# Attention step of an audio tower: row maxima side by side, q and k projected in two parts, next rows normalised earlier

## The edit

On VectorE the two row maxima follow each other, and the low half of the transposed rows is taken after the split of the maxima. The normalisation of batch b+3 (in step 1 with its wait for the inverse roots) comes right behind that, then the addition of the attention's output and the statistics, and then the rotation, join and splits. On TensorE the first four of the six products of q and k are issued where all six were, and the last two after the transpose of the maxima. That transpose gets a wait for the low half of the transposed rows. On ScalarE the maxima are saved before q and k, and the high half of q is copied after the exponential of half 0.

```diff
-            def project(o, b, p, cols):
+            def project(o, b, p, cols, terms=range(len(split_terms))):
...
-            def qk(b, p):
+            def qk_of_high(b, p):
                 pe.wait_ge(xT_hi, at(b, 1))
                 pe.wait_ge(rope_done, b)
-                project(qk_ps[:, :], b, p, slice(0, 2 * C)).then_inc(qk_ready, 1)
+                project(qk_ps[:, :], b, p, slice(0, 2 * C), range(2 * CT))
+
+            def qk_of_low(b, p):
+                project(qk_ps[:, :], b, p, slice(0, 2 * C), range(2 * CT, 3 * CT)).then_inc(qk_ready, 1)
...
# TensorE, step
                 if has_front:
-                    qk(at(b, 2), p)
+                    qk_of_high(at(b, 2), p)
                 if has_conv:
                     conv(PAIRS - 1)
                 if has_out:
                     out_proj(at(b, -2))
+                if has_front:
+                    pe.wait_ge(xT_lo, at(b, 3))
                 max_t(b)
+                if has_front:
+                    qk_of_low(at(b, 2), p)
# VectorE, step
                 row_max(b, 0, at(b, 3) if has_front else NB)
-                if has_front:
-                    low_xT(n, p)
                 row_max(b, 1, 0)
                 split_max(b)
                 if has_front:
-                    rotate(n)
+                    low_xT(n, p)
+                if has_root:
+                    ve.wait_ge(first_root, ROOT_OPS)
+                if has_next:
+                    norm1(at(b, 3))
                 if has_out:
                     add_attention(o)
+                    stats(o, s_stats2)
                 if has_front:
+                    rotate(n)
                     join(n)
                     split_k(n)
                 if has_v:
                     low_v(at(b, 1), (r + 1) % 4)
-                if has_root:
-                    ve.wait_ge(first_root, ROOT_OPS)
-                if has_next:
-                    norm1(at(b, 3))
...
-                if has_out:
-                    stats(o, s_stats2)
# ScalarE, step
-                if has_front:
-                    save_qk(n)
                 if has_conv:
                     save_conv(PAIRS - 1)
                 save_mT(b)
                 if has_front:
+                    save_qk(n)
+                exp(b, 0)
+                if has_front:
                     high_q(n)
-                exp(b, 0)
                 exp(b, 1)
```

More of the change, by code:

```diff
@@ L489, in _, with qk @@
             split_terms = [(i, j, k) for i, j in ((0, 0), (0, 1), (1, 0)) for k in range(CT)]
-            def project(o, b, p, cols):
-                for n, (i, j, k) in enumerate(split_terms):
+            def project(o, b, p, cols, terms=range(len(split_terms))):
+                for n in terms:
+                    i, j, k = split_terms[n]
                     if n == 2 * CT:
                         pe.wait_ge(xT_lo, at(b, 1))
-                    x = mm(o, xT[p][:, i, k, :], wqkv[:, j, k, cols], start=n == 0, stop=n == len(split_terms) - 1)
+                    x = mm(o, xT[p][:, i, k, :], wqkv[:, j, k, cols], start=n == 0, stop=n == len(split_terms) - 1,
+                           skip_group_check=True)
                 return x
-            def qk(b, p):
+            def qk_of_high(b, p):
                 pe.wait_ge(xT_hi, at(b, 1))
                 pe.wait_ge(rope_done, b)
-                project(qk_ps[:, :], b, p, slice(0, 2 * C)).then_inc(qk_ready, 1)
+                project(qk_ps[:, :], b, p, slice(0, 2 * C), range(2 * CT))
+            def qk_of_low(b, p):
+                project(qk_ps[:, :], b, p, slice(0, 2 * C), range(2 * CT, 3 * CT)).then_inc(qk_ready, 1)
+            def qk(b, p):
+                qk_of_high(b, p)
+                qk_of_low(b, p)
             def v(b, p):
```

## What the kernel has to compute

```python
h = _L0_tok_ref(x, ...)
h = h + _L0_attn_ref(_layernorm(h), ...)
h = h + _L0_ffn_ref(_layernorm(h), ...)
# inside attention
q = concatenate([q_c, _apply_rope(q_e, cos, sin)], axis=-1)
k = concatenate([k_c, _apply_rope(k_e, cos, sin)], axis=-1)
scores = where(causal, einsum('bhqd,bhkd->bhqk', q, k) * scale, -inf)
att = softmax(scores)
y = einsum('bhqk,bhkd->bhqd', att, v) ... @ Wc
```

## The kernel as it stood

| | us |
|---|---|
| time, median of 3 runs | 453.36 (452.91 to 454.0) |
| the profiled execution's own time | 451.35 |
| its span | 449.5 |
| TensorE busy, of the span | 362.5 (81%) |
| VectorE busy | 330.8 (74%) |
| ScalarE busy | 236.4 (53%) |
| GpSimd busy | 209.9 (47%) |
| window 60 to 185 us: TensorE / VectorE / ScalarE busy | 108.64 / 103.05 / 82.08 |
| same window, granted TensorE clock | 0.97 |

### Profiler output for the unedited kernel

How to read it: one execution, slowest core, us unless ns; L and a number is a source line. 1 busy time by engine, 2 the same in 40 slices (tenths; PEclk the granted TensorE clock), 3 DMA queues, 4 the chain that set the end, 5 groups by cost and what they waited for, 6 DMA issues and landing times. The chain is left out here.

```text
span 449.5 us, 10458 instructions
## 1 busy us (share of the span) xinstructions
PE 362.5 (81%) x3932; PEld 242.0 (54%) x3932; DVE 330.8 (74%) x740; ACT 236.4 (53%) x365; POOL 209.9 (47%) x162
## 2 busy tenths in 40 slices
PE   5979698899889987672331189999999999999992
PEld 3434365566656665452220137676767676767672
DVE  0989788878887877678998256878687878757531
ACT  2735466676677666133000059494949484848530
POOL 3300655335534545089300443848484748471523
PEclk9998899999999998565555569999999999999997
DMA  8928253344235750000505111646464646463413
GB/s 273 350 48 233 56 98 65 73 67 98 58 70 77 84 80 14 13 12 1 192 1 187 48 50 33 169 116 171 112 172 114 167 117 170 111 168 79 47 13 36
DMA packets 55607, 45.46 MB, mean 101 GB/s; under 512 B 35121, under 2 KB 51506, under 8 KB 54962
## 3 DMA queue, kind: packets, MB, share of 16 engines
q1 hardware_dynamic: 49426, 36.44, 30.9%
q0 software_dynamic: 6144, 8.52, 10.5%
HBM read 28.11 MB, written 8.45 MB: 81 GB/s over the span
## 5 line engine op out<-in xcount | busy, mean ns | idle before, releaser
L370 POOL TENSOR_TENSOR ph<-pT,ph 128x1024 f16<-128x1024 f32 x31 | 65.5, 2135 | 89.7 <-ACT ph L1202 89.7
L699 PE MATMUL ring<-qkT,wh 128*128 128x512 f16 x384 | 87.8, 387 | 1.4 <-DVE qkT L1156 1.4
L1405 POOL DMA_INDIRECT out<-parts,token_of x32 | 68.4, 2139 | 34.4 <-DVE parts L1172 30.1
L1398 POOL DMA_INDIRECT got<-token_rows,token_of x32 | 40.2, 1257 | 83.7 <-DVE token_of L1136 40.5
L1363 ACT ACTIVATE xwin<-ring,b1e 128x512 f16<-128x512 f32 x64 | 44.0, 687 | 57.4 <-PE ring L699 56.0
L1161 DVE TENSOR_TENSOR xwin<-pT,xwin 128x512 f16<-128x512 f32 x64 | 44.2, 691 | 39.3 <-ACT pT L1368 39.2
L699 PEld LDWEIGHTS ring<-qkT,wh 128*128 128x128 f16 x384 | 37.7, 99 | 46.0 <-issue 3.5
L1368 ACT ACTIVATE pT<-ring,b1e 128x512 f32<-128x512 f32 x64 | 43.6, 680 | 0.0
L718 PE MATMUL ring<-wh,xwin 128*128 128x256 f16 x384 | 43.2, 273 | 0.0
L718 PEld LDWEIGHTS ring<-wh,xwin 128*128 128x128 f16 x384 | 37.6, 98 | 4.3
L820 DVE TENSOR_REDUCE front<-ring 128x8 f32<-128x1024 f32 x32 | 39.1, 1227 | 0.9
(11 more groups left out here) (208 smaller groups left out, 751.5 us busy)
## 6 DMA issues: line engine op xcount, KB each, us to landing
stage<-in_w SPq DMA_DIRECT2D x16, 1024.0 KB, 7.3
stage<-in_wd SPq DMA_DIRECT2D x3, 1024.0 KB, 9.9
token_rows<-rows SPq DMA_DIRECT2D x1, 2112.0 KB, 7.9
out<-resid SPq DMA_DIRECT2D x16, 128.0 KB, 1.7
b<-in_b SPq DMA_DIRECT2D x1, 1024.0 KB, 19.4
later<-in_later SPq DMA_DIRECT2D x1, 777.0 KB, 16.0
xwin<-in_xwin SPq DMA_DIRECT2D x2, 384.0 KB, 8.7
early<-in_early SPq DMA_DIRECT2D x1, 644.0 KB, 12.7
```

Source lines behind the costliest of these rows:

```text
L370: e.tensor_tensor(ph[:, 1, h, :], pT[:, h, :], ph[:, 0, h, :], ALU.subtract).then_inc(p_lo[half], 1)
L699: x = mm(o, W1[p][i][:, k, f * P:(f + 1) * P], gT[j][:, k, :], start=n == 0, stop=n == len(split_terms) - 1)
L1398: gp.indirect_dma_start(got[p][:, t, :], None, table, bass.IndirectOffsetOnAxis(ap=token_of[:, e, t:t + 1], axis=0)).then_inc(got_in, 16)
L1405: gp.indirect_dma_start(out_rows, bass.IndirectOffsetOnAxis(ap=token_of[:, e, t:t + 1], axis=0), contrib[:, t, :], None, compute_op=ALU.ad ...
```

## On the chip

The edit cost 1.9% of the run time.

| | before | after |
|---|---|---|
| median, us | 453.68 (452.91 to 454.6) | 463.04 (459.9 to 463.59) |
| the profiled execution's own time | 451.35 | 462.98 |
| its span | 449.5 | 461.2 |

The ratio is 1.0191, with a 95% interval of 1.0141 to 1.0241. The change makes the kernel slower by 9.4 us.

A forecast was written before the change was run, and what follows sets the result against it. The prediction took TensorE as nearly always busy in an 8.89 us loop step, held at two waits. From 453.4 us it took 12 x 0.47 us and added 1 us for ScalarE and 1 us for step 1: 449.8 us, range 446.8 to 453.6.

The forecast's parts named there:

- about 2.5 us earlier: VectorE, attention loop: the normalisation moves from behind the splits of k and v to right behind the maxima.
- The first wait should vanish: TensorE's transpose of the next rows waits for VectorE's normalised rows, 5.6 us over 12 times; gain near 0.47 us a step.
- the sum: Forecast total: 453.4 - 12 x 0.47 + 1 + 1, about 449.8 us.
- The second wait should stay: TensorE's second score product waits for the saved maxima, 5.5 us over 15 times; claimed to remain.
- The way to slower: ScalarE stands still at the copy of q, second exponential behind it: 0.7 us a step, near 457 us; slower given 0.16.
- 1 us to ScalarE's new order: ScalarE, loop: exponential of half 0 precedes the copy of q, leaving almost no slack; 1 us lost over the loop.
- 1 us for the earlier wait for the inverse roots: VectorE, step 1: the 0.9 us wait comes some 2.5 us earlier and also holds the rotations; 1 us more.
- The later phases: Phases after the attention loop: they hang on its end and should keep their length.

## Looking back

### Why the prediction was wrong

The change costs 9.4 us (453.68 to 463.04 us, ratio 1.0191, interval 1.0141 to 1.0241), where about 450 us was forecast. The main cause is that the normalisation of the next rows, moved up to right behind the row maxima, now starts on VectorE while GpSimd's 4.2 us pair of subtractions runs, and is held until that pair ends: its mean went from 403 to 1,972 ns. With nothing but the normalisation moved in the kernel before, the kernel took 463.3 us (ratio 1.0218, interval 1.0139 to 1.0298). With the whole change kept and GpSimd's pair cut to two subtractions of 0.67 us (part of the computation left out), the normalisation took 404 ns and the kernel 440.72 us. The same cut in the kernel before, where the two do not meet in the loop, left the mean step at 8.81 us.

- The step that failed was to carry the normalisation's 0.40 us over to its new place. The prediction moved it "about 2.5 us earlier" and counted only what would no longer wait for it. It never asked what GpSimd was doing then, though GpSimd's pair in the same timeline ran from 110.12 to 114.34 us and the new place lay inside it. The changed kernel starts the normalisation 3.1 us after the first maximum; on the old timeline that is 113.4 us, and an end 0.15 us behind the pair makes 1.1 us in place of 0.40 (an estimate from these rows). The first one in the loop took 1.15 us, and once the steps had stretched the later ones took 1.98 to 2.08 us: the old timeline shows that the two meet, and not how long the hold becomes.
- "The first wait should vanish" was right. TensorE's wait for the normalised rows, 5.6 us before, is gone. With GpSimd's pair cut short in both kernels, the change gained 6.4 us (447.13 to 440.72), where the sum had 3.6.
- "The second wait should stay" was wrong as read in the totals: it fell from 5.5 to 0.7 us. TensorE reaches that place with two products of q and k still to do, and they fill the time. With the short GpSimd pair the step was 8.10 us, a gain of 0.71 us a step and not 0.47.
- The way to slower was named in its form and not in its cause: the join ending after the first exponential, ScalarE idle before the copy of q, the second exponential behind it. ScalarE waited there 13.5 us in 12 steps, about 1.1 us each (10.2 us in 13 in the kernel before, where both exponentials came behind the copy), and the step grew by 0.58 us, where this way had 0.7 less 0.47. The prediction gives no reason why the join would be late; with the short GpSimd pair, and so a normalisation of 0.40 us, ScalarE did not wait for it.
- The sum charged 1 us to ScalarE's new order. That order is not what made the kernel slower: with the copy of q put back before the exponentials, and the rest of the change kept, the kernel took 475.48 us. Whether the order costs the 1 us when the join is in time was not measured.
- The first steps were charged 1 us for the earlier wait for the inverse roots. From step 0 to step 2 the changed kernel lost 1.9 us. In step 1 the wait itself was 1.0 us. Another part is that the low half of q at 47.73 us took 1.45 us in place of 0.42 while GpSimd's pair ran (46.77 to 51.15 us); in the kernel before it started at 44.92 us, just ahead of the pair.
- The later phases kept their length, as forecast: 279.55 us from the last step's maximum to the end before, 280.01 after.

Only a part of the 1.57 us of longer normalisation becomes longer step (8.81 to 9.39 us, 0.58 us). VectorE had idle time that took up the rest: it was busy 84.5% of the loop before and 95.1% after, which makes, as an estimate, 7.4 of 8.81 us and 8.9 of 9.39 us, so about 1.5 us more work and 0.9 us less idle time a step. How much of the step each wait accounts for was not isolated. The granted clock of TensorE from 65 to 165 us was 0.97 after the change and 1.00 before; what share of the loss that is was not measured apart.

The parts of the change also depend on each other. With the normalisation and the statistics put back behind the splits and the rest of the change kept, TensorE waited 1.7 us a step for the normalised rows, VectorE waited 1.7 us a step for TensorE's output projection, the granted clock was 0.80 from 65 to 165 us, and the kernel took 486.1 us. The place that works lies between: behind the rotation's products, where GpSimd's pair has just ended (115.32 against 115.40 us), the normalisation took 403 ns, the step 8.41 us, and the kernel 449.21 us (ratio 0.9909, interval 0.9868 to 0.995).

### What to carry to other kernels

An instruction's duration belongs to its place. Before moving a VectorE instruction whose operands all lie in SBUF, lay its new start over GpSimd's timeline, and in the result compare the mean duration of what was moved before looking at any wait. Expect the meeting to shift as the steps stretch: here the hold grew from 1.15 to 2.06 us over the first three steps of the loop. If it meets a long GpSimd instruction, let VectorE work that reads PSUM go first. And when a reorder is made of several parts, ask which of them is only affordable because of another: here the rest of the change kept without the early normalisation took 486.1 us.

### What the runs showed of the hardware

- The hold lasts for the one GpSimd instruction that is running, and not for the pair. In step 0 of the changed kernel the low half of q started inside the first subtraction (46.77 to 48.90 us) and ended at 49.18, 0.28 us after it, with the second still to run until 51.15. Every held normalisation in the loop started inside the second subtraction and ended 0.15 us after it. The rows are GpSimd's pair and two of VectorE's instructions:

```profile
46.77 4.38 POOL L370 TENSOR_TENSOR ph<-pT,ph 128x1024 f16<-128x1024 f32 x2 [26.05 <-ACT ph L1213]
```

```profile
47.73 1.45 DVE L820 TENSOR_TENSOR parts<-qk,parts 128x256 f16<-128x256 f32 x1
49.10 2.09 DVE L987 SCALAR_TENSOR_TENSOR wr_parts<-later,wr_parts 128x16 f16<-128x16 f32 x1
```

- The kernel before had one such meeting too, outside the loop: the split of the router's weights took 2.10 us for 16 columns, and 0.16 us in the changed kernel with the short GpSimd pair, where no subtraction of GpSimd ran beside it. GpSimd's pair had started at 45.03 us there, so the effect could be read in the trace before the change:

```profile
45.26 2.10 DVE L976 SCALAR_TENSOR_TENSOR wr_parts<-later,wr_parts 128x16 f16<-128x16 f32 x1
```

- Which VectorE instructions are held: the normalisation (one tensor and two columns of scalars in SBUF), the low half of q (1.45 us in place of 0.42), and the small split of the router's weights (2.09 us for 128x16 in place of 0.16). The row maxima (1.22 us), the rotation and the subtraction for the transposed rows (0.41 us), all reading PSUM, kept their length inside the pair, and so did twelve aggregations of statistics in SBUF (0.91 us from 46.79 us, inside the pair, as long as in the kernel before, where they ended ahead of it).
- The normalisation took 0.40 us for 256 fp32 columns, no less than a two-input subtraction of that size (0.41 us), and was held all the same.
- With the normalisation and the statistics put back and the rest of the change kept, TensorE waited 1.7 us in each step, its granted clock from 65 to 165 us was 0.80, and the step was 2.67 us longer than in the kernel before, where the clock was 1.00. How much of that is the clock and how much the waits was not measured apart.
